# The row scale of a delta-rule chunk as one reciprocal, and one small product on GpSimd

## What was changed

The exponential of minus the logits of beta is no longer made into beta itself. VectorE adds 1 and clamps at 1e38, which leaves 2/beta; the 32x192 reciprocal goes. ScalarE's copy out of PSUM multiplies by -0.5, so that `per_beta` holds -1/beta for every row. For each chunk VectorE multiplies the norm squared, read from PSUM, by `per_beta` and takes the reciprocal, which is `bneg`. The product with `e_out` goes to GpSimd, behind the square root of the norm. The counts of the semaphore `norm_v` go from four to three a chunk, the output matmuls wait for its second where they waited for the first, and `n_and_weights` and `weighted_keys` get explicit waits.

```diff
-                v.tensor_scalar(beta[:], beta[:], 1.0, 0.5, ALU.add, ALU.mult).then_inc(s["ab_used"], 1)
-                v.wait_ge(s["ab_used"], b + 1)
-                v.reciprocal(beta[:], beta[:]).then_inc(s["beta_v"], 1)
+                v.tensor_scalar(beta[:], beta[:], 1.0, MOST, ALU.add, ALU.min).then_inc(s["beta_v"], 1)
...
-                A(beta_s[:], bank[3][0:L, 4 * CH * H:5 * CH * H], ACT.Copy).then_inc(s["beta_s_a"], 1)
+                A(per_beta[:], bank[3][0:L, 4 * CH * H:5 * CH * H], ACT.Copy, scale=-0.5).then_inc(s["beta_s_a"], 1)
...
                 def roots_in(q):
...
                     v.tensor_scalar(vnorm[q % SLOTS][:], norm_bank(q)[0:L, at:at + H], 1e-6, None, ALU.add).then_inc(s["norm_v"], 1)
-                    v.wait_ge(s["norm_v"], k + 1)
-                    v.reciprocal(inv[:], vnorm[q % SLOTS][:]).then_inc(s["norm_v"], 1)
+                    v.scalar_tensor_tensor(inv[:], norm_bank(q)[0:L, at:at + H], 1e-6, per_beta[:, cs], ALU.add, ALU.mult).then_inc(s["norm_v"], 1)
                     v.wait_ge(s["norm_v"], k + 2)
-                    v.scalar_tensor_tensor(bneg[q % SLOTS][:], inv[:], -1.0, beta_s[:, cs], ALU.mult, ALU.mult).then_inc(s["norm_v"], 1)
-                    v.wait_ge(s["norm_v"], k + 3)
-                    v.tensor_tensor(kend[q % SLOTS][:], bneg[q % SLOTS][:], e_out[:, cs], ALU.mult).then_inc(s["norm_v"], 1)
+                    v.reciprocal(bneg[q % SLOTS][:], inv[:]).then_inc(s["norm_v"], 1)
...
                 def key_roots(m):
-                    pool.wait_ge(s["norm_v"], 4 * (CH * b + m) + 2)
+                    pool.wait_ge(s["norm_v"], 3 * (CH * b + m) + 1)
                     pool.tensor_tensor(vnorm[m % SLOTS][:], vnorm[m % SLOTS][:], plus_half[:], ALU.pow).then_inc(s["vnorm_p"], 1)
+                    pool.wait_ge(s["norm_v"], 3 * (CH * b + m) + 3)
+                    pool.wait_ge(s["gsum_a"], 2 * b + 2)
+                    pool.tensor_tensor(kend[m % SLOTS][:], bneg[m % SLOTS][:], e_out[:, m * H:m * H + H], ALU.mult).then_inc(s["kend_p"], 1)
...
                     def outputs():
-                            pe.wait_ge(s["norm_v"], 4 * (CH * b + q) + 1)
+                            pe.wait_ge(s["norm_v"], 3 * (CH * b + q) + 2)
...
                 def n_and_weights(q, g):
                     if g == 0:
+                        v.wait_ge(s["norm_v"], 3 * (CH * b + q) + 3)
...
                     def weighted_keys(g):
                         v.wait_ge(s["kt_ps"], 2 * itn + g + 1)
+                        if g == 0:
+                            v.wait_ge(s["kend_p"], itn + 1)
```

More of the change, by code:

```diff
@@ L49 @@
 MAGIC = float(1.5 * 2 ** 23)
+MOST = 1e38
 TWO_PI = 2 * float(np.pi)
@@ L141, in build @@
         e_out = sb("e_out", [L, CH * H])
-        beta_s = sb("beta_s", [L, CH * H])
+        per_beta = sb("per_beta", [L, CH * H])
         space = sb("space", [P, 6 * H * P])
@@ L265, in build @@
         names = """first small fourfold const late pad_v x_in res_in ctx_in w_quarter0 w_quarter1 w_quarter2 w_quarter3 w_in0 w_in1 setup_p setup_a setup_v
-            ab_ps zdec_v eb_a ab_used gate_v gpack_v beta_v gtab_p eseg_ps gsum_a beta_s_a eseg_a
+            ab_ps zdec_v eb_a gate_v gpack_v beta_v gtab_p eseg_ps gsum_a beta_s_a eseg_a
             proj_ps raw_a prod_a tap_v conv_v add_p
-            silu_a vsilu_a sq_p norm_ps norm_v vnorm_p p1_ps kt_ps vt_ps dd_p x_v vn_a ks_v
+            silu_a vsilu_a sq_p norm_ps norm_v vnorm_p kend_p p1_ps kt_ps vt_ps dd_p x_v vn_a ks_v
             nc_a mt_v nm0_a np0_p r1_p nr_ps np_a nm_v r_v it_p16 im_p it32_v er_ps er_v rd_ps rd_v rd_p rdt_v wt_p wt_ps wt_a r12_ps r12_a r01_a r01_ps r02_ps rf_a
@@ L1874, in roots_in @@
                 def roots_in(q):
-                    cs, k, at = slice(q * H, q * H + H), 4 * (CH * b + q), 2 * P
+                    cs, k, at = slice(q * H, q * H + H), 3 * (CH * b + q), 2 * P
                     v.wait_ge(s["norm_ps"], (CH + 1) * b + q + 2)
```

## The program it belongs to

```python
beta = 2.0 * sigmoid(x @ Wb)              # per token, householder step i of 3, head
g = -exp(A_log) * softplus(x @ Wa + dt_bias)
k = k * rsqrt(sum(k * k, -1) + 1e-6)
def step(S, inp):
    S = S * exp(gt)
    for i in range(3):
        kS = einsum('bhd,bhde->bhe', ki, S)
        S = S + bi * (ki[..., None] * (vi - kS)[:, :, None, :])
    o = einsum('bhd,bhde->bhe', qt, S)
    return S, o
```

## The kernel as it stood

| | value |
|---|---|
| time, median of 3 runs | 559.95 us (559.69 to 563.26) |
| the profiled execution's own time | 559.25 us |
| its span, slowest core (all 8: 547.4 to 557.5) | 557.5 us |
| busy PE / PEld / DVE / ACT / POOL | 493.5 / 420.7 / 418.7 / 353.3 / 264.6 us |
| chain that ended last: PE, DVE, ACT, issue, POOL | 55%, 20%, 11%, 7%, 4% |
| mean granted TensorE clock, slowest core | 0.954 of full speed |

### One profiled run, no edit

How to read it: one execution, slowest core, us unless ns; L and a number is a source line. 1 busy time by engine, 2 the same in 40 slices (tenths; PEclk the granted TensorE clock), 3 DMA queues, 4 the chain that set the end, 5 groups by cost and what they waited for, 6 DMA issues and landing times.

```text
span 557.5 us, 20038 instructions; the slowest of 8 cores (547.4 to 557.5 us)
## 1 busy us (share of the span) xinstructions
PE 493.5 (89%) x8402; PEld 420.7 (75%) x8402; DVE 418.7 (75%) x1182; ACT 353.3 (63%) x957; POOL 264.6 (47%) x286
## 2 busy tenths in 40 slices
PE   6879988899899999978999888989999997888895
PEld 6758766688888888766878677878888885667774
DVE  0978996678888876086799875878888626798875
ACT  1857775566677664446678654767766547596842
POOL 1416597268666642052169846656775335000030
PEclk7979999699999999989999978989999999889999
DMA  7224295000000020003642000000000600000000
GB/s 213 76 76 151 78 275 159 3 5 3 4 4 4 4 79 9 1 0 88 232 153 76 1 4 4 4 3 4 4 6 3 228 2 2 0 1 0 1 21 19
DMA packets 7337, 27.82 MB, mean 50 GB/s; under 512 B 764, under 2 KB 3024, under 8 KB 4944
## 3 DMA queue, kind: packets, MB, share of 16 engines
q1 hardware_dynamic: 7056, 26.43, 14.6%
q10 hardware_dynamic: 192, 0.12, 0.1%
HBM read 24.99 MB, written 1.55 MB: 48 GB/s over the span
## 4 chain that ended last, share of the span: by engine, by line
PE 55%; DVE 20%; ACT 11%; issue 7%; POOL 4%; DMA 1%; POOLq 0%; SPq 0%; DVEq 0%; ACTq 0%
PE bank L1188 9%; DVE co L1862 6%; PE bank L1373 6%; PE bank L1425 5%; PE bank L1382 5%; PE bank L1283 4%; PE bank L1316 4%; PE bank L1407 3%; PE bank L1417 3%; PE bank L1231 2%; PE bank L1395 2%; PE bank L1326 2%; ACT state_all L722 2%; PE bank L1266 1%; ACT co L709 1%
## 5 line engine op out<-in xcount | busy, mean ns | idle before, releaser
L1188 PE MATMUL bank<-xT,w_part 128*128 128x256 f32 x512 | 123.6, 399 | 9.0 <-DVE co L1862 4.8
L1188 PEld LDWEIGHTS bank<-xT,w_part 128*128 128x128 f32 x512 | 100.1, 200 | 28.5 <-issue 9.5
L1862 DVE SCALAR_TENSOR_TENSOR co<-bank,first_table,co 128x253 f32<-128x253 f32 (+2 forms) x252 | 100.3, 472 | 27.7 <-ACT co L709 27.7
L801 ACT ACTIVATE desk<-bank 96x256 f16<-96x256 f32 x64 | 23.9, 374 | 60.3 <-PE bank L1316 60.3
L709 ACT ACTIVATE co<-bank,first_table 128x256 f32<-128x256 f32 x112 | 46.1, 486 | 24.6 <-PE bank L1188 24.5
L1933 DVE STREAM_TRANSPOSE desk<-desk 96x256 f16<-96x256 f16 x64 | 28.1, 440 | 27.3 <-ACT desk L801 27.1
L438 POOL TENSOR_TENSOR state_all<-state_all 128x512 f32<-128x512 f32 x14 | 17.7, 1267 | 64.2 <-ACT state_all L722 64.2
L516 POOL TENSOR_TENSOR r_and_v<-space,ones 32x256 f32<-32x256 f32 x48 | 34.5, 719 | 15.5 <-PE bank L1373 9.0
L1911 DVE SCALAR_TENSOR_TENSOR state_all<-bank,e_in,r_and_v 128x128 f32<-128x128 f32 x128 | 35.3, 337 | 8.5 <-PE bank L1425 8.3
L1316 PE MATMUL bank<-desk 32*32 32x64 f16 (+1 forms) x1920 | 33.1, 186 | 8.8 <-issue 3.2
L1316 PEld LDWEIGHTS bank<-desk 32*32 32x32 f16 x1920 | 23.7, 93 | 20.6 <-issue 16.8
(11 more groups left out here) (313 smaller groups left out, 1273.9 us busy)
## 6 DMA issues: line engine op xcount, KB each, us to landing
w_part<-in_w_parts SPq DMA_DIRECT2D x17, 1024.0 KB, 5.9
w_part<-in_w_parts SPq DMA_DIRECT2D x4, 256.0 KB, 7.2
w_o<-in_w_o SPq DMA_DIRECT2D x1, 1024.0 KB, 10.2
xT<-in_xT SPq DMA_DIRECT2D x2, 256.0 KB, 5.0
xwk<-in_xwk SPq DMA_DIRECT2D x1, 512.0 KB, 10.9
xwq<-in_xwq SPq DMA_DIRECT2D x1, 512.0 KB, 12.4
xwo<-in_xwo SPq DMA_DIRECT2D x1, 512.0 KB, 14.3
x_tok<-in_x SPq DMA_DIRECT2D x2, 256.0 KB, 11.1
```

The lines of the kernel that those rows point to most:

```text
L1188: ins = MM(bank[proj_bank(b, n, q)][:, T * j:T * j + T], w_bank[e][:, q, k, DH * j:DH * j + DH], xT[:, k, :], start=(k == 0), stop=(k == K ...
L1862: v.scalar_tensor_tensor(o, src[:, j, 0:T - late_by], conv_w[:, tile, k:k + 1], o, ALU.mult, ALU.add).then_inc(s["tap_v"], 1)
```

## On the chip

New time over old: 0.9919, so faster.

The changed kernel takes 557.43 us (median of 20 runs) against 561.34 us of the kernel before (20 runs); the ratio is 0.9919, with a 95% interval of 0.9891 to 0.9947, or 4.5 us of 561.34. The medians are of all executions; the ratio leaves out those in which cores of one die were slowed together.

The account below looks back on a forecast made before the run. TensorE was taken to bound most of the kernel, VectorE the stretch changed. Twice 0.7 + 1.7 us, plus 0.5 and 1 us, made 6.3 us; about a quarter absorbed left 4.8 us, hence 555.2 us, range 551.0 to 559.5.

Parts of the forecast that it names:

- The main cause: First two chunks' row scales: GpSimd holds VectorE products of two SBUF tiles; reading PSUM, the product should take about 0.2 us.
- the second product, of the row scale and the decay: Row scales of the first two chunks: this product leaves VectorE, part of freeing about 0.7 and 2.1 us.
- For chunk 0: Row scale of chunk 0 in each batch: unheld product and reciprocal free about 0.7 us, counted twice.
- For chunk 1: Row scale of chunk 1: about 2.1 us freed, of which TensorE takes 1.5 to 1.9; 1.7 us entered the sum.
- the gain of chunk 1 for the first batch as well: Both batches show the stretch on their chain, so 0.7 + 1.7 us was counted twice, 4.8 us.
- a quarter of its sum for TensorE's own queue: Whole kernel: about a quarter of the 6.3 us gain is absorbed by TensorE's own queue, leaving 4.8 us.
- the dropped reciprocal of beta: Before work that also waits for TensorE: dropping this 1.34 us VectorE instruction gains 0.5 us.
- shorter VectorE work in the later chunks: Later chunks: each loses one short VectorE instruction, mostly beside busy TensorE; 1 us in all.
- The way to the other side: All 16 chunks: GpSimd's product and later output matmuls cost 0.3 us each, convolution waits absorb the freed stretch; 563 us.

## Looking back

### Why the prediction was right in the sum, and where its steps missed

The kernel became faster by 4.5 us (ratio 0.9919, 0.9891 to 0.9947; that is 3.0 to 6.1 us); forecast were 4.8 us, and the measured time lies in the range given.

The main cause is the one that was forecast. Before, the row scale of a chunk was a VectorE product of two SBUF tiles, and while GpSimd's wide adds ran it was held: 0.88 us in chunk 0 and 2.29 us in chunk 1, for 96x8 elements. After, the product reads one tensor from PSUM and takes 0.14 to 0.15 us in all 16 chunks of every core, in chunk 0 right through an add. When that one operand alone was taken from SBUF again, the product took up to 2.5 us and the ratio to the kernel before was 1.0015 (0.9966 to 1.0064). The Trainium skill, "SBUF — State Buffer", section "Who interferes with whom", states the rule: a VectorE instruction with two SBUF inputs contends with a GpSimd instruction that reads SBUF, and the port pair that the two engines share is an exclusive lock. The traces agree: held at two SBUF tensors (0.88 us beside an add of 1.27 us), not at one and PSUM (0.15 us), and not at the reciprocal of one tensor (0.20 us).

That the second product, of the row scale and the decay, had to leave VectorE also holds: put back there alone, it took up the wait itself (2.38 us in chunk 1, where it had taken 0.16 us behind the held product). The time from chunk 1 to 2 of the second batch was 10.93 us again, as before the change, and the ratio 0.9968 (0.9931 to 1.0005). The part of the change that looks like mere load balancing is needed for the other part to pay.

The sizes. For chunk 0 the prediction had 0.7 us, measured are 0.93 and 0.92 us in the two batches. For chunk 1 it had 1.7 us; in the second batch 1.51 us were won on every core. It took the two chunks for independent, which they are not. With the hold of chunk 0 gone, the row scale of chunk 1 starts 0.93 us earlier, while GpSimd's adds stay where they were to 0.15 us, and it is done 0.8 us before they start. So part of the 1.51 us comes from chunk 0. How much is not shown, as no run holds the product of chunk 1 alone; a product of two SBUF tiles at that point would, as an estimate, have been held for some 0.45 us, which is what it mostly took beside the same GpSimd product in later chunks of the run with the operand in SBUF, or longer if it had been passed over once more.

One step failed: it counted the gain of chunk 1 for the first batch as well. There chunk 2 followed 13.06 us after chunk 1, against 12.32 us before. TensorE ran out of instructions in the middle of a projection, up to 6.46 us on one core, while loads of small packets filled the DMA queues. The wait was there before the change too, 1.67 to 2.35 us on six of eight cores; why it grew was not tried. Where a core had no such wait, chunk 2 followed after 10.9 us before and 9.42 us after, so the 1.5 us was there and the wait used it up. With the loads moved to a later stage chunk 2 followed after 9.42 us on seven of eight cores. The prediction allowed a quarter of its sum for TensorE's own queue (6.3 us less a quarter is 4.7, not quite the 4.8 that it took), but as a general discount; it named neither the place nor the loads. Moving them brought no gain that stands out from the noise (ratio 0.9915, 0.9877 to 0.9952): 1.5 us were lost again where the loads went. How much of the first batch's gain could be kept is open.

Two terms were small. The prediction gave 0.5 us for the dropped reciprocal of beta. With it put back, the normalisation between the batches starts 5.31 us after the step that makes `beta` ready, without it 4.95 us: 0.36 of 1.34 us is left there, as VectorE waits for TensorE for 1.05 us instead, and at the start of the first batch nothing is left. So the term was about right, if the 0.36 us reaches the end; the whole time of that run, 0.9935 (0.9885 to 0.9985), is too wide to say. It gave 1 us for shorter VectorE work in the later chunks. From chunk 3 to 7 the kernel after is 0.55 us shorter in the first batch and 0.44 us longer in the second, with cores 64.5 to 68.2 us apart, so nothing of that 1 us can be seen.

That the sum came so near is therefore in part luck. What can be told apart by place is 0.93 + 0.92 us in chunk 0, 1.51 - 0.74 us in chunk 1 and 0.36 us between the batches, 3.0 us in all, at the lower end of the measured interval; chunk 0 gave more than its share, chunk 1 far less than twice 1.7 us, and the discount made up for it.

The way to the other side that the prediction named, a cost of about 0.3 us a chunk for GpSimd's extra product and the later release of the output matmuls, did not come about: the product takes 0.20 us in 16 chunks, 3.3 us of GpSimd, and the stages of the later chunks, where it runs too, show no loss outside their spread over the cores.

### What to carry to other kernels

A tiny instruction whose longest duration is ten times its median (here 2.29 us against 0.22 us) is a sign that something holds it: look at what ends when it ends, and at where its operands lie. A VectorE product of two SBUF tiles beside busy GpSimd may be rewritten to take one tensor from PSUM, where it lies there anyway; here both such products of the stretch had to go, or the wait moved to the one that was left. A hold that goes also moves what comes behind it: see what the next instruction now runs beside. Before counting a gain twice because a stage runs twice, compare the two passes: what else runs beside the first (loads, instruction packets) may take it back.

### What the runs showed of the hardware that was not expected

A held VectorE instruction does not always get in between two GpSimd instructions that follow one another: it was held over two adds in a row (2.29, 2.38 and 2.50 us against 1.25 to 1.28 us for one), and over one only in 1 of 16 cases with the second product back on VectorE (1.22 us). And single-tensor instructions from SBUF to SBUF are not all free of it. Two rows of the kernel before, between the batches:

```profile
242.58 1.26 POOL L442 TENSOR_TENSOR co<-co,state_all 128x512 f32<-128x512 f32 x1
242.64 1.23 DVE L2125 COPY ms<-ones 128x2 f32<-128x2 f32 x1
```

The copy of 128x2 elements took 1.23 us beside the add. In the kernel after, where it started 0.10 to 0.12 us before the add, it took 0.17 to 0.19 us on the eight cores. Reciprocals of one SBUF tensor stayed at 0.20 us through such adds in chunk 0, on all cores and in both batches.

TensorE's instructions come late where loads of small packets fill the DMA queues: 1.67 to 2.35 us of waiting before the change and 0.98 to 6.46 us after it, in the middle of a projection, and none there on seven of eight cores once five such loads ran later. Each of 141 waits of over 0.9 us, in six executions, ended 1.0 to 1.6 us after a 16 KB instruction packet had landed.
